# Output products one round later and shorter inverse roots in the second stage of a graph network kernel

### Which function is being tuned?

```python
def L0(features, src, dst, edge_weight, W1, W2, b1, b2):    # 100,000 nodes of 64, 50,000 edges sorted by dst
    aggregated = segment_sum(features[src] * edge_weight[:, None], dst, 100000)
    out = act(features * aggregated @ W1 + b1) + act(aggregated @ W2 + b2)   # act: leaky relu, slope 0.2
    return out * rsqrt(maximum(sum(out * out, axis=1), 1e-12))

def L1(x, edges, edge_weights, W1p, b1p, W2p, b2p, W1u, b1u, W2u, b2u):
    messages = ffn(x[edges[1]], W1p, b1p, W2p, b2p) * edge_weights[:, None]  # two products with gelu
    agg = segment_sum(messages, edges[0], num_nodes)
    out = ffn(concatenate([x, agg], axis=1), W1u, b1u, W2u, b2u)
    return out * rsqrt(maximum(sum(out * out, axis=-1), 1e-12))

x = layernorm(x + L0(x, ...))                               # (x - mean) / sqrt(var + 1e-5)
x = layernorm(x + L1(x, [src, dst], edge_weight, ...))
```

### Which lines change?

The output products, the square, the sum and the scaling of a window move one round later (lag 3 in place of 2), as do the steps behind them; the leaky passes stay at lag 1. The order of steps in a round changes on TensorE, ScalarE and VectorE. One more buffer of rows is kept (7 in place of 6), and there is one more round (98 + 7). The inverse root of both norms takes nine small steps in place of twelve: one step guards both (maximum and added epsilon, from a small constant tile `eps`), one seeds, four make a first step of higher order, three a last step.

```diff
-                SB, SY, SW, SM = 6, 4, 3, 3
+                SB, SY, SW, SM = 7, 4, 3, 3
...
+                eps = sb("eps", [P, 2, R], F32, c)
...
-                ROUNDS = NWIN + 6
+                ROUNDS = NWIN + 7
...
                         pe.wait_ge(loaded[0], 16)
                         idle_work(9)
                         for t in range(ROUNDS):
+                            of(t, 3, outputs, 0)
                             of(t, 2, products, 2)
-                            of(t, 4, turn_neighbours)
-                            of(t, 2, outputs, 0)
-                            of(t, 5, turn_back)
-                            of(t, 2, outputs, 1)
-                            of(t, 4, first_product)
+                            of(t, 3, outputs, 1)
+                            of(t, 5, turn_neighbours)
                             of(t, 1, turn, 0)
                             of(t, 1, turn, 1)
                             of(t, 1, products, 0)
+                            of(t, 6, turn_back)
                             of(t, 1, turn, 2)
+                            of(t, 5, first_product)
                             of(t, 1, products, 1)
-                            if 2 <= t <= 3:
+                            if 2 <= t <= 4:
                                 idle_work(8)
-                            of(t, 4, second_product)
+                            of(t, 5, second_product)
                     @block.scalar
                     def _(act):
...
                         act.activation(g1[:, 0:1], ident[:, 0:1], ACT.Gelu).then_inc(preset, 1)
                         act.wait_ge(preset, 1)
                         for t in range(ROUNDS):
-                            of(t, 5, second_gelu)
+                            of(t, 6, second_gelu)
                             of(t, 2, slope, 2)
-                            of(t, 3, square_centred)
-                            of(t, 4, neighbours_in)
-                            of(t, 5, take)
-                            of(t, 2, square)
+                            of(t, 4, square_centred)
+                            of(t, 3, square)
+                            of(t, 5, neighbours_in)
                             of(t, 1, evict, 0)
-                            of(t, 4, first_gelu)
                             of(t, 1, evict, 1)
                             of(t, 1, slope, 0)
+                            of(t, 6, take)
                             of(t, 1, evict, 2)
+                            of(t, 5, first_gelu)
                             of(t, 1, slope, 1)
                     @block.vector
...
                             dve.wait_ge(squared, i + 1)
                             dve.tensor_reduce(v2[i % 2][:, 0, :], sq_o[:, :, :], AX_X, ALU.add).then_inc(summed_o, 1)
-                        def roots(t):
-
-                            at = slice(0 if t - 2 < NWIN else 1, 2 if t >= 3 else 1)
-                            v, r = v2[t % 2], root[t % 2]
-                            if t >= 3:
-                                dve.wait_ge(summed_y, t - 2)
-                                dve.tensor_scalar(v[:, 1, :], v[:, 1, :], LN_EPS, None, ALU.add).then_inc(guarded, 1)
-                            if t - 2 < NWIN:
-                                dve.wait_ge(summed_o, t - 1)
-                                dve.tensor_scalar(v[:, 0, :], v[:, 0, :], L2_EPS, None, ALU.max).then_inc(guarded, 1)
-                            dve.wait_ge(guarded, min(t - 1, NWIN) + max(t - 2, 0))
-                            v, r = v[:, at, :], r[:, at, :]
-                            a, b, e, u = (m[:, at, :] for m in mid)
-
+                        def roots(u):
+
+                            at = slice(0 if u - 2 < NWIN else 1, 2 if u >= 3 else 1)
+                            if u >= 3:
+                                dve.wait_ge(summed_y, u - 2)
+                            if u - 2 < NWIN:
+                                dve.wait_ge(summed_o, u - 1)
+                            v, r = v2[u % 2][:, at, :], root[u % 2][:, at, :]
+                            a, b, e, q = (m[:, at, :] for m in mid)
+                            link(dve.scalar_tensor_tensor(out=v, in0=v, scalar=L2_EPS, in1=eps[:, at, :], op0=ALU.max, op1=ALU.add))
                             link(dve.tensor_scalar(r.bitcast(I32), v.bitcast(I32), -0.5, float(RSQRT_SEED), ALU.mult, ALU.add))
-                            for _ in range(3):
-                                link(dve.scalar_tensor_tensor(out=a, in0=r, scalar=-0.5, in1=v, op0=ALU.mult, op1=ALU.mult))
-                                link(dve.tensor_tensor(b, a, r, ALU.mult))
-                                link(dve.scalar_tensor_tensor(out=r, in0=b, scalar=1.5, in1=r, op0=ALU.add, op1=ALU.mult))
+
+                            link(dve.tensor_tensor(a, v, r, ALU.mult))
+                            link(dve.tensor_tensor(b, a, r, ALU.mult))
+                            link(dve.scalar_tensor_tensor(out=e, in0=b, scalar=-10.0 / 3.0, in1=b, op0=ALU.add, op1=ALU.mult))
+                            link(dve.scalar_tensor_tensor(out=q, in0=e, scalar=5.0, in1=r, op0=ALU.add, op1=ALU.mult))
+
+                            link(dve.scalar_tensor_tensor(out=a, in0=q, scalar=-27.0 / 1024.0, in1=v, op0=ALU.mult, op1=ALU.mult))
+                            link(dve.tensor_tensor(b, a, q, ALU.mult))
+                            link(dve.scalar_tensor_tensor(out=r, in0=b, scalar=0.5625, in1=q, op0=ALU.add, op1=ALU.mult))
                         def scale(i):
                             s = i % SY
...
                             if 0 <= t - lag < NWIN:
                                 what(t - lag, *more)
+                        dve.memset(eps[:, 0, :], 0.0)
+                        dve.memset(eps[:, 1, :], LN_EPS).then_inc(eps_set, 1)
+                        dve.wait_ge(eps_set, 1)
                         for t in range(ROUNDS):
+                            of(t, 3, sum_outputs)
+                            if 3 <= t < NWIN + 4:
+                                roots(t - 1)
+                            of(t, 3, scale)
+                            of(t, 1, leak, 0)
+                            of(t, 1, leak, 1)
+                            of(t, 3, add_rows)
+                            of(t, 4, normalize)
+                            for q in range(3):
+                                of(t, 0, multiply, q)
+                            of(t, 1, leak, 2)
+                            of(t, 3, sum_centred)
                             of(t, 5, weight)
                             of(t, 5, sum_runs)
-                            of(t, 2, sum_outputs)
-                            if 2 <= t < NWIN + 3:
-                                roots(t)
-                            of(t, 2, scale)
-                            of(t, 1, leak, 0)
-                            of(t, 3, normalize)
-                            of(t, 1, leak, 1)
-                            of(t, 2, add_rows)
-                            of(t, 1, leak, 2)
-                            for q in range(3):
-                                of(t, 0, multiply, q)
-                            of(t, 2, sum_centred)
         def last_rows():
             c = ExitStack()
```

More of the change, by code:

```diff
@@ L676, in second_edges @@
                     "multiplied", "turned", "turned_in", "z_up", "sloped", "leaked", "o_up"))
-                squared, summed_o, squared_y, summed_y, guarded, chain, scaled, added, normed = (sem(f"{q}1") for q in (
-                    "squared", "summed_o", "squared_y", "summed_y", "guarded", "chain", "scaled", "added", "normed"))
+                squared, summed_o, squared_y, summed_y, eps_set, chain, scaled, added, normed = (sem(f"{q}1") for q in (
+                    "squared", "summed_o", "squared_y", "summed_y", "eps_set", "chain", "scaled", "added", "normed"))
                 nt_up, nt_in, mixed, gelu1, mixed2, gelu2, weighted, summed, turned_back, taken, preset = (sem(f"{q}1") for q in (
                     "nt_up", "nt_in", "mixed", "gelu1", "mixed2", "gelu2", "weighted", "summed", "turned_back", "taken", "preset"))
-                ROUNDS = NWIN + 6
+                ROUNDS = NWIN + 7
                 def wide(t):
```

### What does the profiler show before the change?

The page is one execution under the profiler, slowest core; times in us unless marked ns, Lnnn a source line. Parts: engine busy times, 40 slices in busy tenths (PEclk is TensorE's granted clock), DMA queues, the critical chain, the costliest instruction groups (busy, mean ns, idle before and its releaser), DMA issues. The chain is left out here.

```text
span 3268.8 us, 36046 instructions
## 1 busy us (share of the span) xinstructions
PE 2142.5 (66%) x10223; PEld 1650.6 (50%) x10223; DVE 2326.8 (71%) x5189; ACT 1205.4 (37%) x2142; POOL 2143.8 (66%) x1774
## 2 busy tenths in 40 slices
PE   1016545444555432787777777777877788769997
PEld 1015444444444432565555556655655566535654
DVE  7579888788778832566776666677667767648888
ACT  1112112111111100344444444444444444359897
POOL 7737888888888887355554545555555555349898
PEclk9996555555555555777777777777777777779999
DMA  9637666666665554444444444444444444136665
GB/s 225 163 69 146 132 117 124 116 120 129 114 128 100 89 92 69 129 120 113 115 115 122 121 110 115 114 116 119 124 114 114 124 120 115 50 124 222 220 218 173
DMA packets 766515, 413.74 MB, mean 127 GB/s; under 512 B 490376, under 2 KB 722232, under 8 KB 766320
## 3 DMA queue, kind: packets, MB, share of 16 engines
q1 hardware_dynamic: 666528, 334.43, 38.4%
q0 software_dynamic: 99792, 77.01, 13.7%
HBM read 231.31 MB, written 179.98 MB: 126 GB/s over the span
## 5 line engine op out<-in xcount | busy, mean ns | idle before, releaser
L369 PE MATMUL sums<-xg,weigh 128*128 128x64 f32 x1960 | 423.5, 410 | 583.4 <-DVE weigh L467 191.6
L749 POOL DMA_INDIRECT state<-ms,sorted_sidx x391 | 380.0, 972 | 619.5 <-ACT ms L899 514.8
L325 POOL DMA_INDIRECT table<-ms,sidx x391 | 615.6, 1574 | 175.6 <-issue 118.0
L369 PEld LDWEIGHTS sums<-xg,weigh 128*128 128x128 f32 x1960 | 409.4, 320 | 614.4 <-issue 332.0
L798 PE MATMUL o_p<-cenz,leaky 128*128 128x65 f32 x2352 | 474.5, 380 | 209.9 <-DVE leaky L946 183.5
L798 PEld LDWEIGHTS o_p<-cenz,leaky 128*128 128x128 f32 x2352 | 459.1, 296 | 234.4 <-DVE leaky L946 204.9
L736 POOL DMA_INDIRECT box<-table,sorted_dst x391 | 439.6, 1124 | 142.5 <-issue 118.3
L312 POOL DMA_INDIRECT xg<-in_x,node_src x391 | 383.2, 980 | 120.0 <-issue 105.8
L788 PE MATMUL z_p<-turned_s,wz 128*128 128x512 f32 x588 | 364.8, 706 | 42.4 <-issue 27.5
L969 DVE TENSOR_REDUCE v<-sq_o 128x12 f32<-128x780 f32 x98 | 94.7, 966 | 408.9 <-issue 343.4
L419 ACT ACTIVATE ms<-sums 128x256 f32<-128x256 f32 x98 | 37.5, 383 | 719.9 <-DMA table<-ms,sidx 670.2
(11 more groups left out here) (136 smaller groups left out, 3842.7 us busy)
## 6 DMA issues: line engine op xcount, KB each, us to landing
box<-table SPq DMA_DIRECT2D x97, 768.0 KB
table<-rows SPq DMA_DIRECT2D x97, 512.0 KB
pair<-state SPq DMA_DIRECT2D x97, 512.0 KB, 3.9
run<-runs SPq DMA_DIRECT2D x196, 128.0 KB
xin<-in_x SPq DMA_DIRECT2D x97, 256.0 KB
state<-y SPq DMA_DIRECT2D x97, 256.0 KB
out<-y SPq DMA_DIRECT2D x97, 256.0 KB, 2.2
table<-zeros SPq DMA_DIRECT2D x24, 1024.0 KB
```

The source lines that it names most:

```text
L325: pool.indirect_dma_start(out=table[:, :], out_offset=bass.IndirectOffsetOnAxis(ap=sidx[:, i:i + 1], axis=0), in_=ms[k % MR][:, b, :], in_ ...
L369: last = pe.matmul(sums[k % 2][:, a * D:(a + 1) * D], block_of(k, b)[:, a * P:(a + 1) * P], xg[:, k * WT + b, :], start=b == a, stop=b == ...
L749: pool.indirect_dma_start(out=state[:, :], out_offset=bass.IndirectOffsetOnAxis(ap=sorted_sidx[:, of:of + 1], axis=0), in_=ms[k % SM][:, b ...
```

### How long did it take before?

| | |
|---|---|
| median of 3 runs | 3265.23 us (3263.42 to 3269.02) |
| profiled execution, its own time | 3270.55 us |
| its span in the trace | 3268.8 us |
| busy of the span: TensorE, VectorE, ScalarE, GpSimd | 66%, 71%, 37%, 66% |
| granted TensorE clock, mean | 0.705 of full speed |

### What was predicted before the run?

A ring through three engines was taken to bound the 15.7 us round; cut, the engines bound it at 12.7 us. Saving 98 x 3.0 = 294 us, less 13 us for the added round, gave 2985 us, range 2905 to 3090 us.

### What happened to the run time?

Change in run time: -4.8%.

The changed kernel takes 3114.61 us (median of 10 runs) where the kernel before takes 3273.72 us on the same chips: a ratio of 0.952, 95% interval 0.95 to 0.9541. It is faster by some 159 us, a little over half of what was forecast. One of its ten executions took 6655.37 us; the ratio is that of the fast ones. All of the gain lies in the rounds of the second stage, which ran past 2,790 us before: its last sum of squares starts at 2854.5 us. By the starts of the 98 sums of squares in the traces, the mean round falls from 15.67 to 13.98 us; the first sum comes 11.6 us later (1346.1 for 1334.5 us, the added round), and from the last sum to the end it is 414 us in both.

The account below looks back on a forecast made before the run.

Parts of the forecast that it names:

- what was forecast: Whole kernel: a saving of 294 us over 98 rounds less 13 us for the added round, about 280 us.
- the added round: Second stage: one more round from the deeper pipeline, claimed to cost 13 us.
- the ring: Second stage, before: leaky pass, output products, square, sum, roots, scaling through three engines bound the round, about 15.7 us on average.
- a round's head start for the leaky rows: Output products take rows finished a round earlier; outputs, square, sum, roots and scaling then leave about 11 us.
- the wait of the output products for the leaky rows: TensorE, second stage, before: a link of the claimed ring, 117.6 us of waiting in 1000 us.
- the round of 12.7 us: Second stage after the change: engines bound the round, taken as 12.7 us with some waits left.
- TensorE's 12.3 us: TensorE's busy time a round, from 314.94 of 400 us at a granted clock of 0.71.
- GpSimd's busy time leaves room: Second stage: GpSimd, busy 207.82 us, was claimed to leave room.
- VectorE's share: VectorE's gapless work a round: 11.2 us before, about 10.7 us after the shorter roots.
- the saving of the roots: Sum to scaling: twelve small steps become nine, about 0.6 us saved a round at 0.2 us a step.
- The clock: TensorE's granted clock, 0.71 before: with fewer gaps more work should run at the upper of its two levels.

### Why was the prediction half right?

**The gain came from the order of steps, as forecast, but the ring closed at another link than the one named.** The prediction said that the kernel before was bound by a ring (leaky pass, output products, square, sum, roots, scaling) and that a round's head start for the leaky rows cuts it. With the new order alone, on the old roots, the kernel took 3128.04 us beside 3300.24 us for the kernel before (0.9479, 0.9458 to 0.95), as good as the whole change (0.952). VectorE's wait for the square, 4.09 us in 95 of 98 rounds and 408.9 us in all, is down to 32.9 us (24.5 and 8.4) in the whole stage.

But the wait of the output products for the leaky rows was not what held up the sum. In TensorE's old list the transposes of `turn_back` stand between the two halves of the output products, and they wait for VectorE's last step before the sum. Of the kernel before, two lines of VectorE and TensorE (timeline), one of ScalarE, and the transposes' group (1500 to 2500 us):

```profile
2023.02 0.75 DVE L960 TENSOR_TENSOR_SCAN total<-run,total,g 128x256 f32<-128x256 f32 x1
2023.82 0.69 PE L826 MATMUL ffo<-ident,total 128*128 128x128 f32 x2 [1.43 <-DVE total L960]
...
2027.00 0.82 ACT L873 ACTIVATE sq_o<-o_p 128x780 f32<-128x780 f32 x1 [2.07 <-issue]
```

```profile
L826 PE MATMUL ffo<-ident,total 128*128 128x128 f32 x126 | 43.3, 447 | 49.7 <-DVE total L960 49.7
```

In all 98 rounds TensorE is through with the first half and idle for 0.16 to 3.17 us before these transposes, and they start 0.06 us after VectorE's step has ended (here at 2023.77). The second half runs from 2024.30 to 2026.96 us, the square follows, and the sum starts at 2027.86, 4.09 us after VectorE's step, as in 94 other rounds. So the ring ran through VectorE's whole round of 11.2 us and these 4.09 us, which the roots do not touch. The change also moves these transposes away from there; their wait is down from 49.7 to 0.2 us in the same 1000 us. An estimate from the recorded times: moving them alone would bring the second half forward by TensorE's idle time before them, 0.81 us on average, and by the 0.48 us from their start to that of the second half, some 1.3 of the 4.09 us. No run did that, so how much of the gain the head start itself made is not shown.

**The step that failed is the round of 12.7 us.** The prediction took 12.7 us from VectorE's 10.7 and TensorE's 12.3 us, said that GpSimd's busy time leaves room, and thereby took GpSimd out of the sum. The rounds came out at 13.98 us on average, 98 x 1.28 = 125 us more, nearly all of the 130 us from the predicted 2985 to the measured 3114.61 us. Nearly all lie between 10.5 us, about what VectorE's work takes, and 19.7 us; in the long ones TensorE's results came up to 8 us after their recorded ends. What holds TensorE up are the indirect transfers that GpSimd issues, eight in a round. The kernel before issued as many; there 13% of TensorE's semaphore updates were over 1 us late, and after the change 32%. Without the four gathers of each round, nearly all rounds were 10.5 to 11.4 us and the kernel took 2777.2 us, 0.8419 of the time before; with the same gathers going into buffers that nobody reads, it took 3060.76 us (0.9412); with a third of their bytes, 3069.2 us (0.9438); with four more scatters in their place, 3075.76 us (0.9462); with GpSimd kept as busy by fills of its own, 2779.11 us (0.8535). The plain loads, twice the gathers' bytes, could be taken away without a gain that shows (3123.33 us, 0.9469). So from gathers that are only transferred to no gathers at all it is 3060.76 - 2777.2 = 284 us: more than the change gained.

The Trainium skill, page "SBUF — State Buffer", section "Who interferes with whom", says that a DMA never contends with a compute engine and that TensorE and ScalarE never wait on anyone. Of the plain loads the runs agree (0.9469 without them, 0.952 with them). Of the indirect transfers the measurement says otherwise in its effect: TensorE's late updates go from 32% to none when they are halved. The measurement decides for the time; by which path it comes, and so whether the page's rule on the ports of SBUF itself fails here, no run shows.

**VectorE's share was sized rightly.** Gapless work of about 10.7 us a round was the prediction for VectorE. Without the gathers the mean round was 10.70 us with VectorE busy 379 of 400 us. That the two numbers are alike is in part luck: the saving of the roots, put at 0.6 us a round, was 0.34 us in one round (3.38 to 3.04 us), which makes 11.2 - 0.34 = 10.9 us of the same sum. And the saving bought nothing that these runs can tell: in the new order it is off the path, and in the old order the new roots alone made the kernel slower (3355.1 us beside 3300.24 us, 1.0186). A ring with the roots on it would have made it faster; what made it slower stays open.

**The clock went the way it was forecast.** The granted clock went from 0.71 to 0.85, and to 0.95 without gathers, as TensorE's rounds came closer together. Each is a mean over times at 1.2 and at 2.4 GHz.

**A second, smaller loss was not seen: late gathers at the end of the stage.** The change moved the scatters one round later, and the gathers are issued behind them, but their lead still shrinks to 6.75 windows as it did. In nine rounds near the end VectorE waited 3.3 to 6.3 us each for gathered rows, 46 us in all; with the gathers spread further ahead the kernel took 3061.81 us (0.9424), and the last 17 rounds were shorter by 26 us together.

**The added round was sized rightly:** 11.6 us against 13.

What stays open is by which path four more indirect transfers a round hold TensorE up. No run separates issuing them from moving their rows. In the trace of the changed kernel, packets of the indirect queue are under way in 50% of the 4 us ahead of an update that is over 4 us late and in 19% ahead of one that is on time, while GpSimd's issuing takes up 56% and 51%: a hint at the transfers, no proof. That TensorE's instructions came late is unlikely: the hold-ups of over 4 us fall anywhere between two 16 KB instruction fetches. In the old order the gathers were not taken away, so what they cost there wasn't tried.

### What carries over to other kernels?

An engine with idle time by the busy table can still set the round through its transfers, so before a new balance is worked out from busy times, leave out one kind of transfer at a time and see what the other engines do. When a pipeline is made one round deeper, every prefetch that is issued behind a late step has to be moved by that round too. Before a wait is named as what closes a ring, follow the list of the engine ahead of it: here an unrelated step, put between two halves of a product, was what the next engine waited for. A shorter chain on the path that the profile shows may buy nothing, or less than nothing, when the wait behind it belongs to another engine.

### What did the runs show of the hardware?

- TensorE's results can come far later than its recorded matmuls say: with eight indirect transfers a round 32% of its semaphore updates were over 1 us late, the latest by 8 us; with four, none. Gathers or scatters, 256 or 768 bytes a row made little difference (0.9412 to 0.9462 of the time before). In the order of the kernel before, with eight as well, 13% were late and the latest by 2.3 us, so the order of steps bears on it too.
- The length of a round often changes in steps of about 0.7 us. With no gathers a round is 10.6 us, and about every seventh 11.3 us; in the kernel before the rounds crowd at 15.2, 15.9, 16.6 and 17.3 us, with a smaller group at 15.5; with the new roots in the old order, at 15.9, 16.6 and 17.3 us. What makes the step isn't known.
- In one held-up round of the changed kernel the updates for two groups of four transposes, whose recorded ends are 0.43 us apart, came 0.06 us apart (2015.51 and 2015.57 us), so results that were done seem to be told late and together.
- GpSimd at work with fills of 0.956 us each, 293 of them in 800 us, cost the round nothing (10.71 us beside 10.70 without them).
